# Issuing the float32 products of a linear-attention stage as four 32-column array tiles

### Which function is being tuned?

```python
def step(carry, xs):
    S, z = carry
    qi, ki, vi = xs
    attn = jnp.einsum('bhid,bhjd->bhij', qi, ki) * mask
    num = jnp.einsum('bhij,bhje->bhie', attn, vi) + jnp.einsum('bhid,bhde->bhie', qi, S)
    den = attn.sum(-1) + jnp.einsum('bhid,bhd->bhi', qi, z)
    yi = num / (den[..., None] + EPS)
    S = S + jnp.einsum('bhjd,bhje->bhde', ki, vi)
    z = z + ki.sum(2)
    return ((S, z), yi)
...
x = x + _L0_attn_ref(_layernorm(x, axis=-1), L0_attn_Wq, L0_attn_Wk, L0_attn_Wv, L0_attn_Wo)
x = x + _L0_ffn_ref(...)
x = x + _L1_attn_ref(...)
x = x + _L1_ffn_ref(...)
```

### Which lines change?

Every float32 product with 128 stationary columns in `outputs` and `join` is issued as four products with 32 stationary columns each, which write 32 partitions of the same PSUM tile each and read the same moving columns. The moving columns are cut from 96 to the 65 that are used; the product with SB keeps its 260. The sums and the waits stay as they are.

```diff
@@ -97,6 +98,14 @@
     pe.matmul(out, a_high, b_high, start=start, stop=False)
     pe.matmul(out, a_high, b_rest, start=False, stop=False)
     return pe.matmul(out, a_rest, b_high, start=False, stop=stop)
+
+
+def multiply_by_columns(pe, out, lhsT, rhs, start, stop):
+
+
+    for c in range(0, P, Q):
+        last = pe.matmul(out[c:c + Q], lhsT[:, c:c + Q], rhs, start=start, stop=stop, skip_group_check=True)
+    return last
 
 
 def constants(nc, g):
@@ -258,7 +267,7 @@
 
         def columns(t, unit):
 
-            return t[:, unit * VA:unit * VA + WIDE]
+            return t[:, unit * VA:unit * VA + VA]
 
         def units(t, u0, u1):
             return t[:, u0 * VA:u1 * VA].rearrange("p (u v) -> p u v", v=VA)
@@ -619,23 +628,21 @@
                     if 2 * n + half > 0:
                         pe.wait_ge(y_done, 2 * n + half)
                     pe.wait_ge(v_moved, NV * n + NV)
-                    heads = [(s, b, half * HALF + b * G + s, ob[:, b, s * WIDE:s * WIDE + WIDE])
+                    heads = [(s, b, half * HALF + b * G + s, ob[:, b, s * WIDE:s * WIDE + VA])
                              for b in range(2) for s in range(G)]
                     for s, b, h, to in heads:
-                        last = pe.matmul(to, pk[:, half, b, s * P:s * P + P], columns(vt[n % 3], h),
-                                         start=s == 0, stop=n == 0, skip_group_check=True)
+                        last = multiply_by_columns(pe, to, pk[:, half, b, s * P:s * P + P],
+                                                   columns(vt[n % 3], h), s == 0, n == 0)
                     if n > 0:
 
                         pe.wait_ge(s_done, NJ * n)
                         pe.wait_ge(a_moved, NG * n + NG)
                         for s, b, h, to in heads:
-                            pe.matmul(to, qaT[n % 2][:, h, :], columns(S[n % 2], h), start=False, stop=False,
-                                      skip_group_check=True)
+                            multiply_by_columns(pe, to, qaT[n % 2][:, h, :], columns(S[n % 2], h), False, False)
                         for b in range(2):
                             j = half * 2 + b
                             to = ob[:, b, 0:G * WIDE].rearrange("p (s v) -> p s v", v=WIDE)[:, :, 0:VA]
-                            last = pe.matmul(to, qbT[n % 2][:, j, :], SB[n % 2][:, j, :], start=False, stop=True,
-                                             skip_group_check=True)
+                            last = multiply_by_columns(pe, to, qbT[n % 2][:, j, :], SB[n % 2][:, j, :], False, True)
                     last.then_inc(out_ready, 1)
 
                 def join(n, part):
@@ -649,13 +656,12 @@
 
                         to = columns(jn, u - u0)
                         if u < H:
-                            last = pe.matmul(to, ka[n % 2][:, u, :], columns(vt[n % 3], u), start=True, stop=True,
-                                             skip_group_check=True)
+                            last = multiply_by_columns(pe, to, ka[n % 2][:, u, :], columns(vt[n % 3], u), True, True)
                         else:
                             for i in range(G):
                                 h = (u - H) * G + i
                                 last = pe.matmul(to[i * W:i * W + W, 0:VA], lin[n % 3][:, 1, h, :],
-                                                 columns(vt[n % 3], h)[:, 0:VA], start=True, stop=True,
+                                                 columns(vt[n % 3], h), start=True, stop=True,
                                                  skip_group_check=True)
                     last.then_inc(jn_ready, 1)
```

More of the change, by code:

```diff
@@ L14 @@
 P = 128
+Q = 32
 T = 4096
```

### What did one profiled run look like?

How to read it: one execution, slowest core, us unless ns; L and a number is a source line. 1 busy time by engine, 2 the same in 40 slices (tenths; PEclk the granted TensorE clock), 3 DMA queues, 4 the chain that set the end, 5 groups by cost and what they waited for, 6 DMA issues and landing times. The chain is left out here.

```text
span 2062.1 us, 32403 instructions; the slowest of 8 cores (2052.3 to 2062.1 us)
## 1 busy us (share of the span) xinstructions
PE 1859.2 (90%) x12532; PEld 1419.1 (69%) x12532; DVE 1607.0 (78%) x2879; ACT 885.2 (43%) x1386; POOL 436.6 (21%) x375
## 2 busy tenths in 40 slices
PE   6999999999999999967888879998496899999977
PEld 4899999999999999956877767787482233333323
DVE  6887777777777767579999966877697788888836
ACT  4443443333344444233222226545261566666651
POOL 2000000000000000038778743443334000000000
PEclk9999999999999999979899989999795899999988
DMA  4000000000000000030000000000027222221000
GB/s 135 1 1 12 11 10 11 12 10 11 11 9 1 1 1 1 1 88 1 1 1 1 1 19 1 1 1 1 0 93 153 39 36 38 41 43 36 1 1 10
DMA packets 34886, 43.64 MB, mean 21 GB/s; under 512 B 6824, under 2 KB 32304, under 8 KB 33200
## 3 DMA queue, kind: packets, MB, share of 16 engines
q1 hardware_dynamic: 34448, 40.75, 8.2%
q10 hardware_dynamic: 288, 0.84, 0.3%
HBM read 31.56 MB, written 9.96 MB: 20 GB/s over the span
## 5 line engine op out<-in xcount | busy, mean ns | idle before, releaser
L1947 DVE TENSOR_REDUCE soft_pm<-soft_ring 128x1 f32<-128x512 f32 x512 | 317.9, 680 | 42.9 <-PE soft_ring L2002 42.5
L1937 ACT ACTIVATE soft_pk<-soft_sc 128x1024 f32<-128x1024 f32 x256 | 248.4, 1022 | 170.7 <-PE soft_sc L2024 170.6
L526 ACT ACTIVATE tay_pk<-tay_sc 128x1024 f32<-128x1024 f32 x64 | 65.6, 1025 | 347.0 <-PE tay_ob L637 339.4
L2002 PE MATMUL soft_ring<-soft_k,soft_q 96*128 96x512 bf16 x384 | 137.3, 393 | 4.2 <-DVE soft_pm L1947 4.0
L2034 PE MATMUL soft_acc<-soft_pk,x_V 128*32 128x512 f32 x1024 | 136.4, 605 | 0.4 <-ACT soft_pk L1937 0.4
L652 PE MATMUL tay_jn<-tay_vt,tay_ka 128*128 128x96 f32 x992 | 125.0, 274 | 2.3 <-DVE tay_S L417 1.5
L518 ACT ACTIVATE tay_qaT<-tay_ring 128x512 f32<-128x512 f32 x128 | 76.2, 597 | 116.0 <-PE tay_ring L601 116.0
L652 PEld LDWEIGHTS tay_jn<-tay_vt,tay_ka 128*128 128x128 f32 x992 | 120.4, 191 | 5.1 <-issue 2.7
L625 PE MATMUL tay_ob<-tay_vt,tay_pk 128*128 128x96 f32 x1024 | 123.1, 273 | 0.0
L632 PE MATMUL tay_ob<-tay_S,tay_qaT 128*128 128x96 f32 x992 | 120.9, 275 | 0.0
L393 DVE TENSOR_SCALAR tay_den<-tay_ob 128x8 f32<-128x8 f32 x64 | 10.3, 160 | 140.6 <-PE tay_ob L637 140.6
(11 more groups left out here) (467 smaller groups left out, 5339.4 us busy)
## 6 DMA issues: line engine op xcount, KB each, us to landing
soft_k<-k SPq DMA_DIRECT2D x72, 128.0 KB, 3.7
k<-pj_parts SPq DMA_DIRECT2D x16, 384.0 KB, 2.9
x_X<-in_x SPq DMA_DIRECT2D x3, 1024.0 KB, 15.4
quantized<-tay_piece SPq DMA_DIRECT2D x18, 128.0 KB, 1.7
ffn_quant<-quantized SPq DMA_DIRECT2D x6, 384.0 KB, 8.3
x_k<-k SPq DMA_DIRECT2D x18, 128.0 KB, 3.6
x_we<-in_We SPq DMA_DIRECT2D x2, 1024.0 KB
soft_q<-q SPq DMA_DIRECT2D x93, 16.0 KB, 3.5
```

The costliest lines, as they stand in the source:

```text
L526: act.activation(pk[:, half, :, :], sc[:, :, :], ACT.Square, bias=1.0).then_inc(squared, 1)
L1937: act.activation(pk[:, t % 2, 2 * half:2 * half + 2, :], sc[:, half, :, :], ACT.Exp).then_inc(exp_done, 1)
L1947: dve.tensor_reduce(pm[:, qt, kb:kb + 1], ring[:, bank, :], axis=AX.X, op=ALU.max).then_inc(ring_free, 1)
L2002: pe.matmul(ring[:, bank, :], qst[i][0:KS, qt * P:qt * P + P], kst[i][0:KS, kb * BLK:kb * BLK + BLK], start=True, stop=True).then_inc(ring ...
```

### How long did it take before?

| What | Value |
|---|---|
| median time of 3 runs | 2062.97 us |
| span of the profiled execution (slowest core) | 2062.1 us |
| TensorE busy, whole span | 1859.2 us (90%) |
| VectorE busy, whole span | 1607.0 us (78%) |
| ScalarE busy, whole span | 885.2 us (43%) |
| granted TensorE clock, mean of the cores | 0.954 to 0.959 |
| L652, state update: passes, busy | 992, 125.0 us |
| L625, scores times values: passes, busy | 1024, 123.1 us |
| L632, query features times S: passes, busy | 992, 120.9 us |

### What happened to the run time?

The kernel now needs 4.6% less time.

The changed kernel takes 1973.7 us (median of 4 runs) against 2063.91 us before (median of 4 runs, one more than there were when the forecast was made): ratio 0.9539, 95% interval 0.9479 to 0.9599. The quotient of the two medians above, 0.956, lies within the interval. Forecast were 1980 us, in a range of 1940 to 2035.

The account below looks back on a forecast made before the run. TensorE was taken to bound the first stage; 3.5 us saved per tile less 0.45 for entries gave net 3.0, 94 us over 31 tiles, counted as 83 for tighter handoffs: 1980 us, range 1940 to 2035.

Parts of the forecast that it names:

- That TensorE bounds the first stage: First stage: TensorE busy for all 700.00 us between 100 and 800 us, VectorE for 527.32, so TensorE savings shorten it.
- The price of a small pass, 18.4 ns: 32-column passes with 65 moving columns: 18.4 ns each, so four overlapping take 74 ns for what took 110.
- The saving of 96 passes a tile: First stage, 48 products of two passes per tile of rows: 96 x (110 - 74) = 3.5 us saved.
- the entries into the tiles: Starts of small-tile runs in the first stage: three new entries of 0.15 us per tile take back 0.45.
- No change for the product with 260 columns: 260-column product, 0.90 us for four passes, becomes four tiles: no change counted, give or take 0.8 us per tile.
- 11 us taken off for tighter handoffs with VectorE: First stage: VectorE's handoffs with ScalarE and TensorE become tighter, so 83 us counted instead of 94.
- The strongest way to a slower kernel: Instruction supply in long runs: at 30 ns a pass, 384 small passes take 11.5 us, kernel near 2105; slower: chance 0.09.

### Why was the prediction right, and where it wasn't?

The time was forecast at 1980 us and measured at 1973.7 us (ratio 0.9539, 0.9479 to 0.9599). The main cause is the one that the forecast rested on: several column tiles of the array work at once, so that a product which was issued as a 128-column pass every 110 ns takes 59 ns as four 32-column passes. That the four work side by side, and aren't merely shorter one by one, is inferred: with 260 columns a full pass is issued every 225 ns and a 32-column one every 55 ns. With the columns cut from 96 to 65 but no tiles the kernel took 2064.6 us, ratio 1.0003, with full passes still every 108 to 112 ns; so the tiles are the condition of all of the gain.

The Trainium skill, "TensorEngine Tiling (Array Packing)", section "Key Properties", says that different tiles can load weights and multiply in parallel. The trace agrees: four passes in 59 ns against 110 ns for one full pass.

- **That TensorE bounds the first stage: right.** It was busy for all of 700 us there, the stage became 92.9 us shorter (its end moved from 883.27 to 790.35 us), and the rest of the kernel kept its 1179 us.
- **The price of a small pass, 18.4 ns: mis-sized.** A small pass is one of the four 32-column passes. Its price was taken from a run of 32 small passes up to the start of the full pass behind them, and so held the change back to the full array. Within a long run a small pass takes 14.7 ns (64 in 0.94 us). The saving of 96 passes a tile was forecast as 3.5 us; it is 96 x (110 - 59) = 4.9 us. The best tiles came down from 26.9 to 22.97 us, 3.9 us, when the entries into the tiles, one wait of 0.32 us for VectorE and all else are paid; that would be 3.9 x 31 = 121 us.
- **No change for the product with 260 columns: right.** Four passes took 0.90 us, sixteen small ones 0.88.
- **11 us taken off for tighter handoffs with VectorE: too small a loss, since the larger one was not in the sum.** TensorE waited for VectorE's state update for 5.7 us in 650, and VectorE was busy for only 83% of them. The larger loss is the late instructions: the mean tile saved 3.0 us and not 3.9, 0.9 us in each of 31 tiles, 28 us of the 121. The six tiles in which TensorE stops only for VectorE, for 0.32 us, take 22.97 to 23.00 us. In all but one of the others it stops inside runs of small passes for up to 1.5 us with nothing to wait for that the profile shows; these stops are 19.3 us in 650, 0.7 of the 0.9 us a tile, and the remaining 0.2 isn't accounted for. All 22 of them end 2.2 to 2.8 us after the start of a fetch of 16 KB of instructions.
- **The strongest way to a slower kernel, instructions that don't come fast enough: most likely real, but smaller and of another shape.** It was priced as a steady 30 ns a pass. The trace shows 14.7 ns inside a run, and then stops. The stops go with the rate at which instructions are used up: with 96 moving columns in the tiles, the same number of passes and 82 ns for four, TensorE's waits of this kind were 4.4 us in 650 in place of 19.3; with two tiles of 64 stationary columns, half the passes in the same array time, there were none, the stage ended 16.0 us earlier than with four tiles and the kernel took 1953.6 us, ratio 0.9453 (0.9433 to 0.9474). That the fetch itself is what TensorE waits for is inferred from this and from the times of the packets; no run changed the fetching alone.
- **What the forecast didn't separate: the cut to 65 columns.** With the tiles, and only with them, the columns set the time: 59 ns for 65, 82 ns for 96. With 96 moving columns in the tiles the kernel took 2017.3 us, ratio 0.977 (0.9754 to 0.9785); so the cut, worth nothing in a full pass, makes about half of the gain once the tiles are there.

So the sum came out near partly by luck: a saving read too small (3.5 us a tile for 4.9) and a loss that it left out (the late instructions) offset each other.

The Trainium skill, "Runtime: NRT & Kernel Launch", section "Instruction fetch mechanics", says that an engine's instructions are streamed in blocks of 16 KiB and that the cost of passing from one to the next is mostly hidden. The first agrees with the page of the profile (2.92 MB in 178 packets, 16.4 KB each); the second holds for most fetches here but not for all: of the 116 between 100 and 750 us, 22 were followed by such a stop, the longest of 1.52 us.

### What carries over to other kernels?

When the passes of a run follow each other at one pitch whether they stream 65 or 96 columns (here 108 to 112 ns), the moving columns aren't the limit; here splitting the stationary columns into tiles made them the limit, and only then did cutting unused columns pay. Use the fewest tiles that get there: two of 64 columns took as long as four of 32 (59 ns for a product's pass) with half the instructions, and the instructions had become a cost of their own. Read the price of a pass from the inside of a long run, not up to the start of what follows it, and look for idle time put down to "issue" after a change that multiplies instructions.

### What did the runs show of the hardware that was not expected?

TensorE appears to use up its instructions faster than they come: at 14.7 ns a pass it stopped for 19.3 us in 650, at 20.6 ns for 4.4 us, at 29 ns (64-column tiles) not at all, with a granted clock of 1.00 in all three. In the changed kernel's traces of all eight cores each of the 171 stops of over 0.15 us that were put down to issue ended 2.2 to 2.9 us after the start of a 16 KB fetch. That points to instructions that have only just arrived; what sets this delay stays open. In tiles the time goes by the moving columns, about 0.85 to 0.9 ns a column for a group (59 ns for 65, 82 for 96, 220 for 260), while a full pass of 65 or 96 columns takes 110 ns.
